# A fused vision transformer on eight cores: a new order of the steps ahead of the experts, no filler matmuls, and one root for two layer norms

### What is the reference?

```python
h = embed(x)                                       # 768 -> 192, one class token per image
h = h + attention0(layernorm(h))                   # softmax, 12 heads of 64
h = h + ffn0(layernorm(h))                         # rms norm, int8 rows, ternary weights, silu gate, 512 hidden
h = h + attention1(layernorm(h))                   # rotary, erf weights, 12 heads of 16
x = layernorm(h)                                   # L4, no gains
x = x + attention2(layernorm(x, ln1_g, ln1_b))     # L5; softmax, 12 heads of 16
x = x + moe(layernorm(x, ln2_g, ln2_b))            # L6; 8 experts, top 2, 192 -> 768 -> 192, gelu
return h + x

def layernorm(x, g=1, b=0):
    m, v = mean(x), var(x)
    return (x - m) / sqrt(v + 1e-5) * g + b
```

### Which lines change?

- Each engine's list of steps ahead of the experts is in another order. TensorE's has no `keep` step any more (134 matmuls less), nor the four `resid` steps.
- `residual_turned` of all four tiles is issued in the expert loop, behind `up(4)`.
- The root of L5 no longer waits for x1: its mean is 0 and its variance v / (v + eps), so both roots come from the variance of h, as (v + eps)^-1/2 for L4 and (v (1 + eps) + eps^2)^-1/2 for L5. L5's rows are made from h, and L4's rows (`x1`) are made whenever VectorE's list comes to them.
- The last 64 columns of L6's rows are no longer copied by ScalarE ahead of the transpose; the second transpose takes columns 64 to 191, and VectorE's subtraction writes its result to the other 64 partitions.
- The third weight slot lies at the end of SBUF, where the attentions' tiles are not, so its first rounding waits for attention 0 in place of attention 2. In GpSimd's list the last three `low2` steps, and the clearing, stand behind the root of L6 and behind `second` (a step of the router).

```diff
+SBUF_END = 229344
+SLOT = 4 * (4 * FF + 2 * FM * D)
 ORDER = {
     "tensor": """
...
-        turn2.1 scores2.23 weight2.1 oturn2.0 turn2.2 oturn2.1 oproj2.0 weight2.2 turn2.3 oproj2.1 weight2.3
-        keep_oturn2_0.2 turn6.0 oturn2.2 oproj2.2 oturn2.3 keep_oturn2_1.3 turn6.1 logits.0 oproj2.3 keep_oturn2_2.2 logits.1 turn6.2
-        resid.01 logits.2 turn6.3 keep_oturn2_3.1 resid.2 logits.3 resid.3
+        scores2.2 scores2.3 turn2.1 weight2.0 weight2.1 oturn2.0 turn2.2 oturn2.1 oproj2.0 oproj2.1 turn2.3 weight2.2
+        weight2.3 oturn2.2 oturn2.3 oproj2.2 oproj2.3 turn6.0 turn6.1 turn6.2 turn6.3 logits.0 logits.1 logits.2
+        logits.3
...
     "gpsimd": """
...
-        keys1.1 low1.1 rstd4.01 rstd5.01 rstd4.2 low1.2 rstd5.2 rstd4.3 rstd5.3 low1.3 clear.0 low2.0 low2.1 hx.0 rstd6.0 rstd6.1
-        hx.1 rstd6.2 hx.2 rstd6.3 hx.3 low2.2 low2.3 second.0
+        keys1.0 rstd3.2 rstd3.3 keys1.1 low0.2 rstd5.0 rstd5.1 rstd4.0 rstd4.1 rstd5.2 low0.3 low1.0 rstd5.3 rstd4.2
+        rstd4.3 low1.1 low1.2 low1.3 low2.0 hx.0 hx.1 rstd6.0 rstd6.1 rstd6.2 rstd6.3 second.0 hx.2 hx.3 clear.0
+        low2.1 low2.2 low2.3
...
-        slots.append(expert_slot(2, r))
+        slots.append(expert_slot(2, [slot2_at]))
...
+            def root_again(i):
+                pool.wait_ge(*after(L5, "mv", i))
+                nc.gpsimd.tensor_tensor(rstd5[:, i:i + 1], vare5[:, i:i + 1], halfneg[:, :], ALU.pow
+                                        ).then_inc(LN[i]["rstd"], 1)
...
                 if j == 4:
                     shares_turned()
+                    for i in range(T):
+                        residual_turned(i)
...
                     elif e == 2:
+                        act.wait_ge(A0["op"], T)
+                    elif e == 3:
                         act.wait_ge(A2["s"], T)
...
-                g, b = (0, 1) if L == L5 else (2, 3)
-                nc.vector.scalar_tensor_tensor(y[:, i, 0:D], x1[:, i, :], mv[:, i, 0:1], gains[:, g, :],
+                src, root, g, b = (h, rstd5, 0, 1) if L == L5 else (x1, rstd, 2, 3)
+                nc.vector.scalar_tensor_tensor(y[:, i, 0:D], src[:, i, :], mv[:, i, 0:1], gains[:, g, :],
...
+            def variance_again(i):
+                dve.wait_ge(*after(L4, "mv", i))
+                nc.vector.tensor_scalar(vare5[:, i:i + 1], mv[:, i, 1:2], 1.0 + EPS_LN, EPS_LN * EPS_LN, ALU.mult, ALU.add
+                                        ).then_inc(LN[i]["mv"], 1)
 
             def second_stream(i):
-
                 ln_apply(L4, h, x1, i)
-                dve.wait_ge(*after(L4, "y", i))
-                ln_stats(L5, i, x1)
```

More of the change, by code:

```diff
@@ L67 @@
-        resid.01 logits.2 turn6.3 keep_oturn2_3.1 resid.2 logits.3 resid.3
+        qk0.0 turn1.2 turn1.3 scores0.0 val0.0 val0.1 scores0.1 turn0.0 qk0.1 quant.0 turn0.1 weight0.0 val0.2
+        oturn0.0 val0.3 scores0.2 weight0.1 scores0.3 turn0.2 oturn0.1 oproj0.0 weight0.2 oproj0.1 oturn0.2 turn0.3
+        oproj0.2 rturn.0 weight0.3 up.0 rturn.1 up.1 oturn0.3 oproj0.3 rturn.2 up.2 hturn.0 hturn.1 down.0 rturn.3
+        down.1 up.3 turn3.0 turn3.1 proj1.0 hturn.2 hturn.3 down.2 down.3 scores1.0 scores1.1 turn3.2 turn3.3 proj1.1
@@ L68 @@
+        weight1.0 scores1.2 oturn1.0 weight1.1 oproj1.0 scores1.3 oturn1.1 weight1.2 oproj1.1 turn5.0 oturn1.2
+        weight1.3 oproj1.2 turn5.1 oturn1.3 proj2.0 oproj1.3 turn5.2 scores2.0 turn5.3 scores2.1 proj2.1 turn2.0
+        scores2.2 scores2.3 turn2.1 weight2.0 weight2.1 oturn2.0 turn2.2 oturn2.1 oproj2.0 oproj2.1 turn2.3 weight2.2
+        weight2.3 oturn2.2 oturn2.3 oproj2.2 oproj2.3 turn6.0 turn6.1 turn6.2 turn6.3 logits.0 logits.1 logits.2
+        logits.3
     """,
     "vector": """
-        qk0_out.0 masks.0 softmax0.0 val0_out.01 softmax0.1 qk0_out.1 mean.0 val0_out.2 ternary.0 val0_out.3 norm0.01
@@ L71 @@
[L71 to L75, removed]
@@ L76 @@
-        y6.1 low6.0 res2.2 y6.2 low6.1 res2.3 low6.2 y6.3 low6.3
+        qk0_out.0 masks.0 val0_out.0 softmax0.0 val0_out.1 softmax0.1 mean.0 qk0_out.1 norm0.0 val0_out.2 ternary.0
+        val0_out.3 softmax0.2 norm0.1 softmax0.3 res0.0 rows.0 norm0.2 scale1.0 res0.1 rows.1 scale1.1 int1.0 int1.1
+        res0.2 rows.2 norm0.3 scale1.2 gated.0 root2.0 gated.1 int1.2 root2.1 res0.3 rows.3 scale2.0 scale2.1 scale1.3
+        int2.0 int2.1 int1.3 gated.2 res_f.0 res_f.1 y3.0 gated.3 y3.1 root2.2 root2.3 scale2.2 scale2.3 int2.2 int2.3
@@ L77 @@
+        proj1_out.0 res_f.2 res_f.3 y3.2 y3.3 weigh1.0 weigh1.1 proj1_out.1 norm1.0 weigh1.2 norm1.1 res1.0 y5.0
+        weigh1.3 norm1.2 res1.1 y5.1 norm1.3 x1.0 res1.2 y5.2 res1.3 y5.3 softmax2.0 rparts.0 x1.1 x1.2 softmax2.1
+        softmax2.2 softmax2.3 norm2.0 norm2.1 res2.0 res2.1 x1.3 y6.0 norm2.2 norm2.3 y6.1 res2.2 res2.3 y6.2 y6.3
+        low6.0 low6.1 low6.2 low6.3
     """,
     "scalar": """
-        qk0_out.0 turn1_out.23 exp0.0 magnitude.0 turn0_out.0 exp0.1 qk0_out.1 magic.0 rready.0 turn0_out.1 high0.012
@@ L80 @@
[L80 to L84, removed]
@@ L85 @@
-        turn2_out.1 exp2.2 high2.0 oturn2_out.0 turn2_out.2 high2.1 exp2.3 oturn2_out.1 high2.2 turn2_out.3 high2.3 dup6.0
-        oturn2_out.2 high6.0 dup6.1 oturn2_out.3 high6.1 logits_out.0 gelu_set.0 dup6.2 logits_out.1 high6.2 dup6.3
-        logits_out.2 high6.3 logits_out.3
+        qk0_out.0 turn1_out.2 turn1_out.3 exp0.0 magnitude.0 exp0.1 turn0_out.0 qk0_out.1 turn0_out.1 magic.0
+        oturn0_out.0 exp0.2 high0.0 turn0_out.2 high0.1 high0.2 exp0.3 oturn0_out.1 rready.0 round1.0 oturn0_out.2
@@ new lines @@
+        turn0_out.3 round1.1 rturn_out.0 gate_act.0 rturn_out.1 gate_act.1 oturn0_out.3 round1.2 gated.0 gated.1
+        rturn_out.2 gate_act.2 round2.0 round2.1 round1.3 hturn_out.0 hturn_out.1 rturn_out.3 gated.2 gate_act.3
+        turn3_out.0 turn3_out.1 gated.3 high0.3 round2.2 round2.3 hturn_out.2 hturn_out.3 proj1_out.0 erf1.0
+        turn3_out.2 turn3_out.3 erf1.1 proj1_out.1 erf1.2 oturn1_out.0 erf1.3 oturn1_out.1 gelu_set.0 turn5_out.0
+        oturn1_out.2 high1.0 high1.1 turn5_out.1 oturn1_out.3 proj2_out.0 turn5_out.2 turn5_out.3 exp2.0 proj2_out.1
@@ L88 @@
+        exp2.1 high1.2 turn2_out.0 turn2_out.1 exp2.2 exp2.3 high1.3 high2.0 oturn2_out.0 oturn2_out.1 turn2_out.2
+        turn2_out.3 high2.1 oturn2_out.2 high2.2 oturn2_out.3 high6.0 high6.1 high6.2 high6.3 logits_out.0
+        logits_out.1 logits_out.2 logits_out.3 high2.3
     """,
     "gpsimd": """
-        bias.0 low0.01 bias.1 low0.2 root1.012 low0.3 root2.01 root1.3 root2.2 rstd3.01 root2.3 keys1.0 rstd3.23 low1.0
-        keys1.1 low1.1 rstd4.01 rstd5.01 rstd4.2 low1.2 rstd5.2 rstd4.3 rstd5.3 low1.3 clear.0 low2.0 low2.1 hx.0 rstd6.0 rstd6.1
@@ L92 @@
-        hx.1 rstd6.2 hx.2 rstd6.3 hx.3 low2.2 low2.3 second.0
+        low0.0 bias.0 bias.1 root1.0 root1.1 root1.2 root2.0 root2.1 root1.3 low0.1 rstd3.0 rstd3.1 root2.2 root2.3
+        keys1.0 rstd3.2 rstd3.3 keys1.1 low0.2 rstd5.0 rstd5.1 rstd4.0 rstd4.1 rstd5.2 low0.3 low1.0 rstd5.3 rstd4.2
+        rstd4.3 low1.1 low1.2 low1.3 low2.0 hx.0 hx.1 rstd6.0 rstd6.1 rstd6.2 rstd6.3 second.0 hx.2 hx.3 clear.0
+        low2.1 low2.2 low2.3
     """,
@@ L131, in put @@
             where[0] += (size + 31) // 32 * 32
-            assert where[0] <= 229344, (name, where[0])
+            assert where[0] <= SBUF_END, (name, where[0])
             return got
@@ L142, in build_program @@
         x1 = put(fix, "x1", [R, T, D], F32)
-        y = put(fix, "y", [R, T, 2 * K0], F32)
+        y = put(fix, "y", [R, T, D], F32)
         xf = put(fix, "xf", [128, 2, N], F32)
@@ L165, in build_program @@
         rstd = put(fix, "rstd", [R, T], F32)
+        vare5 = put(fix, "vare5", [R, T], F32)
+        rstd5 = put(fix, "rstd5", [R, T], F32)
         peak = put(fix, "peak", [R, T, NH], F32)
@@ L252, in build_program @@
         O1 = put(r, "O1", [R, T, D], F32)
-        OT1 = put(r, "OT1", [128, T, 2, R], F32)
+        slot2_at = SBUF_END - SLOT
+        assert r[0] <= slot2_at
         r = [ffn_at]
         slots.append(expert_slot(1, r))
+        OT1 = put(r, "OT1", [128, T, 2, R], F32)
         assert r[0] <= w3_at
@@ L295, in build_program @@
         TURNED = (L1, L3, L5, L6)
-        SCALED = (L1, L3, L4, L5, L6)
+        SCALED = (L1, L3, L5, L4, L6)
         def after(L, name, i):
@@ L309, in build_program @@
         A2 = signals("attn2", "q k qz kt v vo s less exp turn pt pv o ot oto op res")
-        RT = signals("router", "dup lo rh rl select hxz hx logits raw k2 ex we weT weTh weTl")
+        RT = signals("router", "lo rh rl select hxz hx logits raw k2 ex we weT weTh weTl")
         X = signals("experts", "web up gelu gate gh gl down ends lowB outA outB")
@@ L466, in _ @@
                      "low0": lambda c: expert_low(0, c), "low1": lambda c: expert_low(1, c), "low2": lambda c: expert_low(2, c),
-                     "rstd4": of_layer(root_var, L4), "rstd5": of_layer(root_var, L5), "rstd6": of_layer(root_var, L6), "hx": residual_sum, "clear": cleared})
```

(21 more changed lines are left out.)

### Where does the old version spend its time?

The page is one execution under the profiler, slowest core; times in us unless marked ns, Lnnn a source line. Parts: engine busy times, 40 slices in busy tenths (PEclk is TensorE's granted clock), DMA queues, the critical chain, the costliest instruction groups (busy, mean ns, idle before and its releaser), DMA issues.

```text
span 234.4 us, 4849 instructions; the slowest of 8 cores (231.4 to 234.4 us)
## 1 busy us (share of the span) xinstructions
PE 220.3 (94%) x1852; PEld 201.4 (86%) x1852; DVE 159.2 (68%) x371; ACT 124.7 (53%) x271; POOL 100.5 (43%) x135
## 2 busy tenths in 40 slices
PE   8969899998999999999999999949999999999993
PEld 8759569587979897998999998839999999999993
DVE  0044544489789988556968147785299999996782
ACT  2001373946465645613155739421598798786662
POOL 8536100045233324343454108462069999993000
PEclk9999999999999999999999999975899999999999
DMA  6999889910006000000000600005100652500001
GB/s 133 204 260 278 181 217 276 379 46 1 4 1 238 0 0 4 0 0 3 0 3 0 238 0 3 0 1 184 55 0 3 235 201 59 213 3 3 0 0 39
DMA packets 6718, 20.30 MB, mean 87 GB/s; under 512 B 1343, under 2 KB 3151, under 8 KB 6376
## 3 DMA queue, kind: packets, MB, share of 16 engines
q1 hardware_dynamic: 5880, 18.58, 25.5%
q0 software_dynamic: 384, 0.84, 2.4%
q10 hardware_dynamic: 432, 0.59, 1.0%
HBM read 19.78 MB, written 0.23 MB: 85 GB/s over the span
## 4 chain that ended last, share of the span: by engine, by line
PE 78%; DVE 8%; DMA 5%; ACT 4%; issue 2%; POOL 1%; ACTq 0%; DVEq 0%; POOLq 0%
PE ps L785 15%; PE ps L507 6%; PE ps L508 6%; DMA wtok<-in_wtok_dram 5%; PE ps L653 5%; PE ps L746 4%; PE ps L598 3%; PE ps L511 3%; PE ps L512 3%; PE ps L794 3%; PE ps L795 3%; PE ps L801 3%; PE ps L799 3%; PE ps L800 3%; PE ps L690 3%; PE ps L582 2%
## 5 line engine op out<-in xcount | busy, mean ns | idle before, releaser
L439 POOL TENSOR_TENSOR e1l<-est,e1h 128x768 fp32r<-128x768 f32 x16 | 30.5, 1922 | 41.4 <-ACT e1h L953 41.3
L1401 DVE TENSOR_TENSOR gl<-graw,gh 128x296 fp32r<-128x296 f32 x48 | 38.1, 793 | 5.3 <-ACT gh L1042 5.0
L785 PE MATMUL ps<-xT,e1h 128*128 128x296 f32 x144 | 36.0, 314 | 0.0
L785 PE MATMUL ps<-xT,e1l 128*128 128x296 f32 x96 | 28.7, 311 | 0.0
L1042 ACT CAST gh<-graw 128x296 fp32r<-128x296 f32 x48 | 21.0, 438 | 10.4 <-DVE graw L1394 5.5
L785 PEld LDWEIGHTS ps<-xT,e1h 128*128 128x128 f32 x144 | 26.3, 201 | 0.0
L1036 ACT ACTIVATE graw<-ps 128x296 f32<-128x296 f32 x48 | 19.9, 415 | 7.4 <-PE ps L785 7.2
L507 PE MATMUL ps<-xf,w 128*128 128x148 f32 x108 | 22.9, 294 | 0.7 <-ACT xf L840 0.7
L1394 DVE TENSOR_TENSOR graw<-graw,ps 128x296 f32<-128x296 f32 x48 | 21.6, 452 | 2.6 <-PE ps L811 2.6
L508 PE MATMUL ps<-xf,w 128*128 128x148 f32 x108 | 22.4, 289 | 0.0
L746 PE MATMUL ps<-ones 128*128 128x128 f32 x134 | 19.5, 284 | 0.0
(11 more groups left out here) (201 smaller groups left out, 527.2 us busy)
## 6 DMA issues: line engine op xcount, KB each, us to landing
est<-in_moe_dram SPq DMA_DIRECT2D x8, 768.0 KB, 5.6
est<-in_moe_dram SPq DMA_DIRECT2D x8, 576.0 KB, 6.7
w<-in_w_dram SPq DMA_DIRECT2D x1, 1152.0 KB, 11.2
win_in<-in_win_dram SPq DMA_DIRECT2D x1, 1024.0 KB, 10.6
w<-in_w_dram SPq DMA_DIRECT2D x5, 192.0 KB, 9.4
xp<-in_x_dram SPq DMA_DIRECT2D x3, 296.0 KB, 7.1
wtok<-in_wtok_dram ACTq DMA_DIRECT2D x3, 192.0 KB, 5.9
wo<-in_wo_dram SPq DMA_DIRECT2D x1, 576.0 KB, 18.7
```

The source lines that it names most:

```text
L439: nc.gpsimd.tensor_tensor(e1l[:, c, :], raw, e1h[:, c, :].bitcast(F32), ALU.subtract).then_inc(W["el"], 1)
L785: mm = nc.tensor.matmul(ps[:, 2 + j % 4, 0:N], wt, xT[:, k, :], start=(n == 0), stop=(n == 4))
L1401: nc.vector.tensor_tensor(gl[:, j % 3, :], graw[:, j % RING, :], gh[:, j % 3, :].bitcast(F32), ALU.subtract).then_inc(X["gl"], 1)
```

### How fast was the old version?

| what | value |
|---|---|
| time, median of 3 (lowest to highest) | 235.82 us (235.39 to 236.1) |
| time of the profiled execution | 236.24 us |
| span of its slowest core, which the rows show | 234.4 us |
| spans of the eight cores | 231.4 to 234.4 us |
| mean granted TensorE clock of a core | 0.977 to 0.983 |
| busy: TensorE, VectorE, ScalarE, GpSimd | 220.3, 159.2, 124.7, 100.5 us |
| fillers among TensorE's work | 134 matmuls, 19.5 us busy |
| first matmul of the expert loop | 161.1 us |

### What happened to the run time?

Run time went up by 2.1%.

The changed kernel takes 240.91 us (median of five; 235.82 us before), a ratio of 1.021 with a 95% interval of 1.0179 to 1.0242: 2.1% slower. The other two took 240.62 and 240.91 us. The profiled execution took 240.62 us, with a span of 238.8 us on its slowest core, core 4 (before it was core 7).

The account below looks back on a forecast made before the run. Ahead of the experts a chain through TensorE, VectorE, ScalarE and GpSimd was taken to bound the kernel, from the first expert matmul TensorE. 235.8 - 5.0 (gains) + 3.7 (clock fall) = 234.5 us, range 229.5 to 240 us.

Parts of the forecast that it names:

- GpSimd's subtractions of expert weights no longer slow VectorE at the last rows of L6: Ahead of the experts: VectorE's last L6 rows speed up, taking some 2.3 us from the chain and TensorE's 2.69 us idleness.
- The change puts those subtractions behind the root: GpSimd's list ahead of the experts: moving the expert-weight subtractions there was the step behind the 2.3 us gain.
- From the first expert matmul on TensorE is the bound: Expert loop: TensorE bounds it, and its work there is unchanged but for eight small transposes that come in.
- L5's root from the variance of h, without a wait for L4's rows: Chain before L5: no wait for x1, its statistics and a second root; 1.5 us gained.
- The residual transposes, moved into the loop, run at 2.4 GHz there: Expert loop: transposes at 2.4 GHz, before at 1.2 GHz; with ScalarE's copy gone, another 1.2 us gained.
- the clock falls once more, in the feed-forward stage: Without fillers TensorE's clock falls there; the dense projections behind run at half speed, about 3.7 us lost.
- Net of everything, -1.3 us by my sum: Whole kernel: 235.8 us less 5.0 us of gains plus 3.7 us of loss gives 234.5 us.
- The way to the other side that I named: Feed-forward stage and second attention: two clock falls of some 4 us each, 1 us of gains lost; 240 us; slower 0.40.

### Why was the prediction wrong?

I forecast 234.5 us with a range of 229.5 to 240 us; it took 240.91 us, slower, outside the range and on the other side. The time up to the first expert matmul got 5.4 us shorter and the expert loop 9.8 us longer. The net loss has one main cause: **GpSimd's work on expert 2, the residual sums and the clearing were put directly behind its step of the router, and VectorE's next router steps stand still while GpSimd works through it. An addition on 74 x 4 elements takes 4.85 us in place of 0.17 us, the router's weights come 4 us late, and TensorE stalls 4.06 us inside the expert loop and then runs 8.7 us at 1.2 GHz.** With GpSimd made to wait for the router's weights, and nothing else changed, the kernel took 233.05 us, 7.9 us less than the changed kernel and 1.3% less than the kernel before.

Point by point:

- *GpSimd's subtractions of expert weights no longer slow VectorE at the last rows of L6, the layer norm ahead of the experts: 2.3 us gained.* Right. The two instructions went from 1.54 and 1.58 us to 0.41 us each, and TensorE's wait behind them from 2.69 to 0.57 us.
- *"The change puts those subtractions behind the root", counted as a pure gain.* This is the step that failed. I asked what the subtractions collided with where they stood, and not what they would collide with where they went. Behind the root of L6 stands the router, a string of tiny VectorE instructions which each wait for the last. TensorE's transposes of the router's weights stand in strict order behind five blocks of matmuls, and that is all the slack it has: in the kernel before the weights were ready at 164.4 us and wanted at 166.8 us, and in the changed kernel with GpSimd waiting they were ready at 160.7 us and wanted at 162.0 us. The work that was put beside it is 6.4 us long, and it held three of the router's steps up by 5.7 us together. With only the last four subtractions put there, in the kernel before, the work was 3.1 us long, the step took 1.47 us, TensorE waited 0.75 us, and the kernel took 234.01 us, 0.9% less than before: it was the length of what was put there that turned the gain into a loss.
- *"From the first expert matmul on TensorE is the bound", and its work there stays the same but for eight small transposes.* True of the kernel before, where nothing held it up there. It was assumed of the changed one, so the loop was taken as a constant but for the eight transposes. It went from 73.3 to 83.1 us; with GpSimd waiting it is 75.3 us, of which 1.98 us are those transposes.
- *L5's root from the variance of h, without a wait for L4's rows: 1.5 us gained.* L4's rows and L5's statistics no longer stand between the residual and L5's root; one of L4's rows (0.29 us at 116.69 us) is still on the chain, ahead of the next residual. From the second half of the rotary attention's projections to the second half of the last attention's, the time went from 31.4 us (97.3 to 128.7) to 28.9 us (97.9 to 126.7), together with the new order; the root was not run by itself.
- *The residual transposes, moved into the loop, run at 2.4 GHz there.* Wrong in the changed kernel: 3.62 us at 1.2 GHz, as the clock had fallen in the stall ahead of them. With the stall gone they took 1.98 us.
- *Without the fillers (matmuls of constants that keep TensorE busy) the clock falls once more, in the feed-forward stage: about 3.7 us lost.* The fall came where it was expected, from about 75 to 89 us, and the first half of the projections behind it took 8.6 us (83.46 to 92.07) in place of 5.9 us (83.54 to 89.47), 2.7 us longer, so the term was sized somewhat high. Eleven fillers put back in that stage, which brought the clock back in front of the projections, gave back 2.4 us.
- *Net of everything, -1.3 us by my sum, all of it ahead of the experts.* The experts started 5.4 us earlier. About 1 us of that is the last residual step (1.11 us), which had stood right ahead of them and was paid in the loop instead; the one before it (0.97 us from 158.91 us) ran while VectorE still worked on L6's last columns (to 159.46 us) and had cost next to nothing. Some 4 us are left, more than counted. Without the fillers the old order took 242.48 us, 6.8 us more than with them; the new order has no fillers either and started its experts 12.1 us sooner than that.
- *The way to the other side that I named, a second fall of the clock around the second attention and 1 us of the gains given back: 240 us.* That its number came near the measured one is luck. A second fall did come, at the end of the last attention (147.0 to 150.4 us), but the experts still started 5.4 us early; the loss was in the loop, from a stall and the fall behind it. Filling the stall with idle matmuls, with the wait left as long, brought the time to 237.03 us; so of the 7.8 us that the loop gets shorter by when GpSimd waits (83.1 to 75.3 us), some 3.9 are the wait and some 3.9 the clock.

Settled by runs: that GpSimd's work behind the router costs 7.9 us, and how the wait and the clock share it. Open: how the gains ahead of the experts share out among the order, the root and the missing copy, and what ends the block. VectorE's step came free with two of the nine GpSimd instructions still to run, and whether a shorter or a broken run would have let it in sooner was not tried.

### What carries over to other kernels?

When work of one engine is moved away from a place where it blocks another, read the other engine's list at the new place too, and set the slack of its instructions there against the length of what is moved; here a chain of tiny instructions that feeds the bounding engine, with 1.3 us of slack, got a run of 6.4 us beside it. Look for single instructions far longer than their size allows before looking at anything else: 4.85 us for 74 x 4 elements names the cause by itself. And where a stall of TensorE stands ahead of dense work, ask what the clock behind it costs as well: here it cost as much as the wait of 4.06 us itself.

### What did the runs show of the hardware?

- VectorE's block went on over several GpSimd instructions in a row. The 74x4 `tensor_scalar` sat 4.85 us through seven of them, of 0.30 to 1.82 us; with the router followed by four low instructions it sat 1.47 us; with GpSimd waiting, 0.17 us. Rows of 74x192 elements with two inputs in SBUF did the same: 3.40 us in place of 0.41 us at 118.76 us of the changed kernel, with three GpSimd instructions beside it. TensorE hardly waited for that one, as its list gave it other matmuls up to 122.2 us; at the router the list gave it none.

```profile
118.63 0.59 POOL L457 TENSOR_TENSOR e<-est,e 128x192 fp32r<-128x192 f32 x1
118.76 3.40 DVE L1101 SCALAR_TENSOR_TENSOR y<-y,rstd,gains 74x192 f32<-74x192 f32 x1 [0.26 <-POOL rstd L415]
119.18 1.00 POOL L458 TENSOR_TENSOR e<-est,e 128x384 fp32r<-128x384 f32 x1
120.14 1.80 POOL L452 TENSOR_TENSOR e1l<-est,e1h 128x768 fp32r<-128x768 f32 x1
```

- A fall of the clock costs by what stands behind it. In the feed-forward stage much of it hit a stretch in which TensorE had little to do (busy 5.6 of the 8 us from 76 to 84 us); behind the stall in the expert loop it hit 8.7 us of dense matmuls.
- 67 fillers, 19.5 us of TensorE's busy time, were worth 6.8 us in the old order, though they compute nothing: without them the clock fell three times more.
